# Four graph layers: the adjacency walked in five alternating sweeps of 512x512 tiles, each split once for two layers

## The edit

The adjacency is taken in whole 512x512 tiles of 1 MB (two units each), in one list of 202 tiles for all four layers. Five sweeps alternate between the tiles at and below the diagonal and those above; 54 tiles are split once and multiplied twice, for the layer that ends and for the one that begins, into two of four PSUM banks. A slab's first half of a sum is parked in SBUF (`part`) until the sweep that ends it. Layers 0, 2 and 3 multiply by W after the adjacency: the slab's sum goes through one matmul with W, which also turns it, and h is used as s directly; layer 1 keeps h W first. The identity is added to diagonal tiles by GpSimd. The degree's row pieces are 28 loads of 1 MB. There are no resident tiles: all loads go through seven 1 MB slots. The order of work on each engine is fixed by `plan()`, from planned times of loads and steps. Cut to its core:

```diff
+def tile_order():
+    tiles = []
+    def add(i, c, *jobs, sums=False):
+        tiles.append((i, c, jobs, sums))
+    def first(i):
+        return (0, "part" if i < HELD else "end")
+    for i in range(SLABS):
+        for c in range(i - 1):
+            add(i, c, first(i), sums=True)
+        if i:
+            add(i - 1, i - 1, first(i - 1))
+            add(i, i - 1, first(i), sums=True)
+    for i, c in [(5, 6), (4, 5), (4, 6), (7, 7), (6, 7), (5, 7), (4, 7)]:
+        add(i, c, (0, "end"))
+    for i in (3, 2):
+        for c in range(LAST, i, -1):
+            add(i, c, (0, "end"))
+    for c in (7, 6, 5, 4):
+        add(1, c, (0, "end"), (1, "part"))
+    for c in (3, 2):
+        add(1, c, (0, "end"))
+    for c in (7, 6, 5, 4, 3, 2):
+        add(0, c, (0, "end"), (1, "part"))
+    add(0, 1, (0, "end"))
+    for c in (3, 2):
+        add(1, c, (1, "part"))
+    for i in (2, 3):
+        for c in range(LAST, i, -1):
+            add(i, c, (1, "part"))
+    add(6, 7, (1, "part"))
+    add(0, 1, (1, "end"))
+    add(0, 0, (1, "end"))
+    add(5, 7, (1, "part"))
+    add(1, 1, (1, "end"))
+    add(1, 0, (1, "end"))
+    add(5, 6, (1, "part"))
+    add(4, 7, (1, "part"))
+    for c in (2, 1, 0):
+        add(2, c, (1, "end"))
+    add(4, 6, (1, "part"))
+    add(4, 5, (1, "part"))
+    for c in (3, 2, 1, 0):
+        add(3, c, (1, "end"))
+    for i in range(4, SLABS):
+        add(i, i, (1, "end"))
+        for c in range(i):
+            add(i, c, (1, "end"), (2, "part"))
+    for i in (3, 2, 1):
+        for c in range(i):
+            add(i, c, (2, "part"))
+    for i, c in [(6, 6), (5, 5), (5, 6), (4, 4), (4, 5), (4, 6), (7, 7), (6, 7), (5, 7), (4, 7)]:
+        add(i, c, (2, "end"))
+    for i in (3, 2, 1, 0):
+        add(i, i, (2, "end"))
+        for c in range(LAST, i, -1):
+            add(i, c, (2, "end"), (3, "part"))
+    for i in (4, 5, 6):
+        for c in range(LAST, i, -1):
+            add(i, c, (3, "part"))
+    for i in range(SLABS):
+        for c in range(i, -1, -1):
+            add(i, c, (3, "end"))
+    return tiles
+TILE_ORDER = tile_order()
+SWEEP0 = 1 + max(g for g, t in enumerate(TILE_ORDER) if t[3])
+UNITS = 2 * len(TILE_ORDER)
...
+def plan():
...
+    def split_tile():
...
+        for hh in range(2):
+            u = 2 * g + hh
+            start = max(land["tile", g] + (5.0 if i == c and jobs[0][0] in (0, 2) else 0.0), clock["hi"], pe_end[u - SPLIT] if u >= SPLIT else 0.0)
+            put("ACT", start, "hi", u)
+            clock["hi"] = start + ROUND
+            start = max(clock["hi"], clock["lo"])
+            put("DVE", start, "lo", u)
+            clock["lo"] = start + REST
+            start = max(clock["lo"], clock["pe"], max(ready.get((layer, c), 0.0) for layer, _ in jobs))
+            put("PE", start, "unit", u)
+            clock["pe"] = start + JOB * len(jobs) + SUMS * sums
+            pe_end.append(clock["pe"])
+        freed["tile", g] = clock["lo"]
+        for layer, tag in jobs:
...
+PLAN, SLOT, BEFORE, LONG = plan()
...
+            for n in LOADS:
+                old = BEFORE[n]
+                if old is not None and old[0] == "tile":
+                    sp.wait_ge(lo_ready, 2 * old[1] + 2)
...
+                    src = adj[(i * SLABS + c) * P:(i * SLABS + c + 1) * P, :]
+                else:
+                    at = sum(len(PIECES[i]) for i in range(n[1])) + n[2]
+                    src = adj_rows[at * P:(at + 1) * P, :]
+                sp.dma_start(raw[:, SLOT[n], :], src).then_inc(landed[SLOT[n]], 16)
...
+            def round_unit(u):
+                g, hh = u // 2, u % 2
+                i, c, jobs, _ = TILE_ORDER[g]
+                n = ("tile", g)
+                act.wait_ge(landed[SLOT[n]], 16 * lap(n))
+                if i == c and jobs[0][0] in (0, 2):
+                    act.wait_ge(eye_added, eyes_done(g))
+                if u >= SPLIT:
+                    act.wait_ge(unit_used, u - SPLIT + 1)
+                nc.scalar.copy(hi[:, u % SPLIT, :], raw[:, SLOT[n], hh * UNIT:(hh + 1) * UNIT]).then_inc(hi_ready, 1)
...
+            def rest_of(u):
+                g, hh = u // 2, u % 2
+                dve.wait_ge(hi_ready, u + 1)
+                src = raw[:, SLOT["tile", g], hh * UNIT:(hh + 1) * UNIT]
+                nc.vector.tensor_tensor(lo[:, u % SPLIT, :], src, hi[:, u % SPLIT, :].bitcast(FP32), ALU.subtract).then_inc(lo_ready, 1)
...
+                if name == "sum":
+                    layer, i = which
+                    p, run = post_no(layer, i), (layer, i, "end")
+                    dve.wait_ge(unit_used, 2 * RUNS[run][-1] + 2)
+                    if p >= 2:
+                        dve.wait_ge(turned, p - 1)
+                    bank = acc[BANK[run][0]]
+                    if has_part(layer, i):
+                        dve.wait_ge(parted, count("ACT", "part", layer, i))
+                        nc.vector.tensor_tensor(o_sb[p % 2][:], part[:, i, :], bank[:], ALU.add).then_inc(summed, 1)
+                    else:
+                        nc.vector.tensor_copy(o_sb[p % 2][:], bank[:]).then_inc(summed, 1)
...
+            def unit(u):
+                g, hh = u // 2, u % 2
+                i, c, jobs, sums = TILE_ORDER[g]
+                pe.wait_ge(lo_ready, u + 1)
+                hs, ls = hi[:, u % SPLIT, :], lo[:, u % SPLIT, :]
+                if sums:
+                    if c == 0 and hh == 0 and i >= 3:
+                        pe.wait_ge(rows_summed, i - 2)
                     for t in range(2):
+                        for part_of in (hs, ls):
+                            last = nc.tensor.matmul(row_ps[i % 2], mean_r[:], part_of[:, t * SLAB:(t + 1) * SLAB],
+                                                    start=c == 0 and hh == 0 and t == 0 and part_of is hs,
+                                                    stop=c == i - 1 and hh == 1 and t == 1 and part_of is ls)
+                for layer, tag in jobs:
+                    run = (layer, i, tag)
+                    bank, old = BANK[run]
+                    if run not in started and old is not None:
+                        if old[2] == "part":
+                            pe.wait_ge(parted, count("ACT", "part", *old[:2]))
+                        else:
+                            pe.wait_ge(summed, post_no(*old[:2]) + 1)
+                    if (layer, c) not in known:
+                        pe.wait_ge(s_lo_ready, s_count(layer, c))
+                        known.add((layer, c))
+                    for t in range(2):
+                        j = c * TILES + hh * 2 + t
+                        a, b = hs[:, t * SLAB:(t + 1) * SLAB], ls[:, t * SLAB:(t + 1) * SLAB]
+                        ends = g == RUNS[run][-1] and hh == 1 and t == 1
+                        nc.tensor.matmul(acc[bank][:], s_hi[layer % 2][:, j, :], a, start=run not in started, stop=False)
+                        started.add(run)
+                        nc.tensor.matmul(acc[bank][:], s_hi[layer % 2][:, j, :], b, start=False, stop=False)
+                        last = nc.tensor.matmul(acc[bank][:], s_lo[layer % 2][:, j, :], a, start=False, stop=ends)
+            def turn(layer, i):
...
+                to, src = turned_o(layer, i), o_sb[p % 2]
                 for k in range(TILES):
-                    last = nc.tensor.matmul(o_ps[:, k, :], src(k), ident[:], is_transpose=True, start=k == 0,
-                                            stop=(not own) and k == TILES - 1)
-                if own:
...
+                    if layer == 1:
+                        last = nc.tensor.matmul(to[:, k, :], src[:, k * P:(k + 1) * P], ident[:], is_transpose=True, start=k == 0,
+                                                stop=k == TILES - 1)
+                    else:
+                        last = nc.tensor.matmul(to[:, k, :], src[:, k * P:(k + 1) * P], w[:, layer, :], start=k == 0,
+                                                stop=k == TILES - 1)
+                last.then_inc(turned, 1)
...
+                if name == "eye":
+                    g = which[0]
+                    i, _, jobs, _ = TILE_ORDER[g]
+                    n = ("tile", g)
+                    if jobs[0][0] == 0:
+                        pool.wait_ge(rows_added, i + 1)
+                    else:
+                        pool.wait_ge(landed[SLOT[n]], 16 * lap(n))
+                    for t in range(TILES):
+                        spot = raw[:, SLOT[n], t * (SLAB + P):t * (SLAB + P) + P]
+                        last = nc.gpsimd.tensor_tensor(spot, spot, ident[:], ALU.add)
+                    last.then_inc(eye_added, 1)
...
```

More of the change, by code:

```diff
@@ L33 @@
 SERIES = [1.0 / 11, 1.0 / 9, 1.0 / 7, 1.0 / 5, 1.0 / 3]
[L40 to L79, removed]
@@ L82 @@
[L82 to L101, removed]
@@ L104, in split_order @@
[L104 to L118, removed]
@@ L156 @@
[L156 to L179, removed]
+HELD = 4
@@ new lines, with tile_at, piece_segments @@
+TILE_ORDER = tile_order()
```

(286 more changed lines are left out.)

1023 lines of the change are left out of this document (394 added, 629 removed).

## The computation

```python
# x: 4096 x 128, adj: 4096 x 4096, all float32
h = relu(layernorm(x));  x = x + L0(h);  h = relu(layernorm(x));  x = x + L1(h)
h = relu(layernorm(x));  x = x + L2(h);  h = relu(layernorm(x));  x = x + L3(h)

# L0:  A = adj + I;  D = 1 / sqrt(A.sum(axis=1));  relu((A * D[:, None] * D[None, :]) @ (h @ W) + b)
# L1:  t = logmap0(proj(mobius_add(proj(mobius_matvec(W, h)), proj(expmap0(b)))))   (row by row)
#      s = adj @ t;  proj(expmap0(relu(logmap0(proj(expmap0(s))))))
# L2:  A = adj + I, D as in L0;  ((A * D[:, None] * D[None, :]) @ h) @ W.T + b
# L3:  relu(adj @ (h @ W))
```

## Baseline

| | kernel before |
|---|---|
| three runs, us | 1012.17, 1012.79, 1013.15 |
| span of the profiled execution, us | 1008.7 |
| busy: TensorE matmuls / VectorE / ScalarE / GpSimd, us | 872.3 / 819.5 / 756.9 / 131.5 |
| read from HBM, MB | 267.85 |
| mean rate over the span, GB/s | 268 |
| chain that ended last: TensorE / VectorE / ScalarE / issue | 43% / 25% / 13% / 11% |

### Its profile

One profiled execution on the slowest core, in us unless ns is written; L12 is line 12 of the kernel. 1 busy time (PEld: TensorE's weight loads), 2 busy tenths in 40 slices (PEclk: granted clock), 3 DMA queues, 4 the chain that ended last, 5 costly groups with the idle time before them and its releaser, 6 DMA issues.

```text
span 1008.7 us, 14157 instructions
## 1 busy us (share of the span) xinstructions
PE 872.3 (86%) x3928; PEld 696.9 (69%) x3928; DVE 819.5 (81%) x1486; ACT 756.9 (75%) x1300; POOL 131.5 (13%) x115
## 2 busy tenths in 40 slices
PE   1177898999998875988889897999999999999998
PEld 0156676877776664766667675787777778888886
DVE  3266779887999987878878878888888889998996
ACT  3977875565799867887777887777777788777775
POOL 1011110000143222021222112000000010000000
PEclk9998999999999988999999999999999999999999
DMA  8998886775364553777777776688888888999993
GB/s 342 360 365 345 336 315 226 263 248 199 123 210 144 174 185 126 290 259 261 255 269 265 276 270 209 232 295 289 299 290 292 288 276 290 352 331 357 351 332 141
DMA packets 74257, 270.55 MB, mean 268 GB/s; under 512 B 8032, under 2 KB 8160, under 8 KB 74080
## 3 DMA queue, kind: packets, MB, share of 16 engines
q1 hardware_dynamic: 73056, 267.88, 75.1%
q10 hardware_dynamic: 1152, 2.10, 0.5%
HBM read 267.85 MB, written 2.10 MB: 268 GB/s over the span
## 4 chain that ended last, share of the span: by engine, by line
PE 43%; DVE 25%; ACT 13%; issue 11%; POOL 5%; DMA 1%; DVEq 0%; ACTq 0%; POOLq 0%; SPq 0%
PE acc L1016 13%; DVE lo L648 13%; PE acc L1018 12%; PE acc L1017 12%; ACT hi L423 5%; ACT raw L564 3%; PE m_ps L1053 2%; ACT h L443 2%; PE row_ps L1022 2%; POOL ln_scale L1189 2%; DVE stats L714 2%; DVE diag L662 1%; DVE o_sb L913 1%; POOL rstd L1185 1%; DVE o_sb L912 1%
## 5 line engine op out<-in xcount | busy, mean ns | idle before, releaser
L648 DVE TENSOR_TENSOR lo<-raw,hi 128x1024 fp32r<-128x1024 f32 x434 | 519.8, 1222 | 97.8 <-ACT hi L423 85.4
L423 ACT CAST hi<-raw 128x1024 fp32r<-128x1024 f32 x434 | 448.3, 1051 | 95.3 <-PE acc L1018 77.1
L1016 PE MATMUL acc<-hi,s_hi 128*128 128x512 f32 x1024 | 420.5, 411 | 79.1 <-DVE lo L648 78.4
L1018 PE MATMUL acc<-hi,s_lo 128*128 128x512 f32 x1024 | 406.0, 397 | 0.0
L1017 PE MATMUL acc<-lo,s_hi 128*128 128x512 f32 x1024 | 405.7, 396 | 0.0
L1016 PEld LDWEIGHTS acc<-hi,s_hi 128*128 128x128 f32 x1024 | 195.7, 191 | 147.0 <-DVE lo L648 63.8
L1018 PEld LDWEIGHTS acc<-hi,s_lo 128*128 128x128 f32 x1024 | 195.9, 191 | 43.3
L1017 PEld LDWEIGHTS acc<-lo,s_hi 128*128 128x128 f32 x1024 | 196.4, 192 | 36.6
L443 ACT ACTIVATE h<-x,ln_bias,ln_scale 128x128 f32<-128x128 f32 (+1 forms) x128 | 52.7, 483 | 58.2 <-POOL ln_bias L1191 50.7
L1189 POOL TENSOR_TENSOR ln_scale<-var_eps,minus_half 128x4 f32<-128x4 f32 x24 | 35.7, 1488 | 341.9 <-DVE minus_mean L725 326.7
L648 DVE TENSOR_TENSOR lo<-res,hi 128x1024 fp32r<-128x1024 f32 x64 | 76.1, 1221 | 5.0 <-ACT hi L423 3.9
(11 more groups left out here) (124 smaller groups left out, 629.0 us busy)
## 6 DMA issues: line engine op xcount, KB each, us to landing
raw<-adj_units SPq DMA_DIRECT2D x434, 512.0 KB, 4.9
raw<-adj_row_units SPq DMA_DIRECT2D x42, 512.0 KB, 5.8
res<-adj_units SPq DMA_DIRECT2D x8, 1024.0 KB, 7.8
diag<-adj_units SPq DMA_DIRECT2D x7, 1024.0 KB, 9.7
x<-x_rows SPq DMA_DIRECT2D x1, 2048.0 KB, 7.7
out_rows<-x ACTq DMA_DIRECT2D x8, 256.0 KB, 6.2
w<-weights SPq DMA_DIRECT2D x1, 256.0 KB, 7.9
bias<-biases SPq DMA_DIRECT2D x1, 192.0 KB, 8.0
```

What stands on the lines that cost most here:

```text
L423: nc.scalar.copy(hi[:, slot:slot + 1, :] if len(src.shape) == 3 else hi[:, slot, :], src).then_inc(hi_ready, 1)
L648: last = nc.vector.tensor_tensor(ls, src, hs.bitcast(FP32), ALU.subtract)
L1016: nc.tensor.matmul(acc[bank][:], s_hi[:, j, :], a, start=first and t == 0, stop=False)
L1018: last = nc.tensor.matmul(acc[bank][:], s_lo[:, j, :], a, start=False, stop=last_unit and t == 1)
```

## Measured

The edit cost 2.6% of the run time.

The changed kernel takes 1037.8 us (median of four runs, 1035.77 to 1042.36) against 1012.48 us before: 1.0257 times as long, 95% interval 1.0232 to 1.0281. The forecast was 897 us.

A forecast was written before the change was run, and what follows sets the result against it. It took DMA to bound the first sweep and TensorE the rest: 205 us, 589 for the remaining products, 37 for slab ends, about 14 for layer 1, tail 8, making 853; about 44 for waits gave 897 us, range 855 to 950.

The forecast's parts named there:

- The first sweep takes 205 us, bound by DMA: First sweep: 63 loads at 2.98 us, 188 us, after about 17 us of start, 205 us, bound by DMA.
- About 44 us for waits: Whole kernel: allowance for TensorE's stalls at the hyperbolic chain (26 us lost before), two other layer ends and tiles used once.
- The slab ends cost TensorE 1.2 us each: At the 32 slab ends: the product with W costs TensorE about 1.2 us each, 37 us.
- The price of a product: After the first sweep: 221 tile products, each 12 matmuls at 0.222 us, 589 us.
- The saved splits are not on the path: Last layer: 132 us saved on VectorE and 113 on ScalarE are off the path; elsewhere this only removes waits.
- The rival named: Fixed engine orders: 4 us further hold-up at each of 32 slab ends, 26 more in the chain; about 1050 us; slower, 0.04.
- The rate of 352 GB/s: Start of the kernel before: DMA binds, 0.93 busy at 352 GB/s, about 2.98 us per 1 MB tile.

## Review

### Why the prediction was wrong

**The main cause.** The changed kernel is slower because its first sweep starves for loads although most of its buffers are empty. From 50 to 150 us four of seven 1 MB slots stood free on average, and 2.7 from there to 200 us, while SyncE, which issues in order, waited 140 of these 150 us, each time for one named slot; the plan had given one slot to several loads in a row, each of which had to wait until ScalarE had summed the one before. Naming for each load the slot that is free longest by the planned times, with every engine's order kept, brought the time from 1037.8 to 998.9 us, from 2.6% slower than before to 1.2% faster.

**"The first sweep takes 205 us, bound by DMA".** This step failed. It priced the sweep's 63 loads at the rate that the start of the kernel before had, and so took for granted that the queue is fed. From 50 to 200 us DMA was busy 0.60 of the time at 235 GB/s, and the sweep's last product ended at 269.3 us. With the slots alone named anew the last of the 63 loads landed at 196.0 us, even before the forecast 205, yet the last product ended at 229.3. What ended the sweep was then TensorE, whose work the sum had left out: besides 420 contraction matmuls the sweep has 224 for the row sums. In that kernel, after the last loads, TensorE was busy without a pause (its matmuls come first in the row; clock, DMA share and GB/s stand at the end):

```profile
195.00:229.40 34.40, 34.40 (x155) 28.14 (x154) 23.73 (x26) 19.16 (x27) 6.58 (x5) 1.00 0.61 224
```

**"About 44 us for waits".** A term too small. It took one sparse stretch of the kernel before and charged for the hyperbolic chain only the 26 us in which TensorE was idle there. With the slots named anew and the products with W planned later, leaving out that chain between layers 0 and 1 saved 40.2 us by itself (982.8 to 942.5 us). Idle time undercounts such a stretch: where TensorE waited, its granted clock fell too, 0.90 on average over the stretch with the chain and 0.97 without, and as many matmuls kept TensorE busy 244 us with it and 230 without.

**"The slab ends cost TensorE 1.2 us each".** The product with W was priced as busy time. It also made TensorE wait for VectorE's sum, 34.3 us in 30 waits, since the plan put it straight behind the slab's last matmul. Planning it 2.6 us later, with nothing else changed, saved 16.8 us (1037.8 to 1021.0). The price of a product was also taken a little low: 0.222 us a matmul, a mean over 676 of which 28 are short transposes, where six long ones in a row in the last layer take 1.36 us, 0.227 each; over 2652 matmuls that is 12 us.

**"The saved splits are not on the path".** The prediction said this of the last layer, and that elsewhere they only remove waits. The sum gave these waits no gain of their own, yet they can be large: in the kernel with both repairs (slots named anew, products with W later), splitting every unit that serves two layers twice cost 60.0 us (982.8 to 1042.8), an upper bound, since the second write waits for the first and no order was planned anew. Over a stretch of such units, 64 unit products (224 to 288 of 512; one is six matmuls) took 117.5 us before and 90.0 after. But the rows, before and then after, show that less than half of this is less waiting: TensorE was idle 14.1 us before and 1.6 after, and the other 15 us are busy time, 464 matmuls against 393, since fewer transposes and products with W fall there:

```profile
553.20:670.80 117.60, 103.46 (x464) 80.31 (x463) 94.79 (x163) 91.68 (x161) 18.86 (x18) 0.99 0.72 250
593.70:683.70 90.00, 88.44 (x393) 72.72 (x392) 56.87 (x106) 49.09 (x90) 12.83 (x15) 1.00 0.57 204
```

The last layer, where TensorE was full before, gained nothing: its last 72 unit products took 99.8 us before and 111.7 after, slab ends included.

**The rival named.** The slower side was given as fixed orders that hold TensorE up at every slab end and in the chain, about 1050 us. The time came near that, but by luck, for it came by another route: the fixed plan did it, above all through the slots that it named for the loads (38.9 us) and less through slab ends, which were worth 17 us and not 128.

**What stays open.** With both repairs the kernel takes 982.8 us, 86 above the forecast. The first sweep is 24 of it, the price of a matmul 12, and the chain costs 40, of which the allowance held 26; that makes about 50, and the rest was not taken apart.

### What to carry to other kernels

A buffer slot that is fixed ahead of time is also an order: check, from issue, landing and last read of each load, how many slots stand empty while the issuing queue waits, before you believe a bandwidth sum. If loads are planned by a simulation, choose slots after all free times are known, or the loads whose end is known early will chain through one slot. Work taken off an engine that is not full can still be worth much where it feeds the full one; price it stretch by stretch, by the pace of the products there, and not from the last layer alone.

### What the hardware showed

The rate of 352 GB/s that the prediction took for a full queue was a mean with pauses: in 40 slices of those 80 us (the kernel before, 20 to 100 us) it lay between 145 and 424 GB/s. With slots refilled as they came free, row pieces and tiles of 1 MB kept 421 GB/s for 45 us (the DMA view of the kernel with the slots chosen anew, 50 to 95 us):

```profile
DMA packets 2600, 18.96 MB, mean 421 GB/s; under 512 B 287, under 2 KB 287, under 8 KB 287
```

The Trainium skill, in "DMA: Bandwidth & Descriptors", section "Where 436 GB/s comes from", names a ceiling of 435 GB/s for the ports into SBUF, with which this row agrees; it also says that for HBM to SBUF "the HBM side (~358) binds", and this row, nearly all of it reads from HBM by one core, is above that, as is the 425 GB/s that the same section names for 16 MB. At the rate of this row a load of 1 MB takes 2.49 us of the queue and not 2.98.

The Trainium skill's same page, section "Anatomy of one DMA — SWDGE (gpsimd) path", says that DMA engines do not wait on semaphores and that the issuing sequencer does so before dispatch. The trace agrees: the 130.1 and 10.2 us of wait from 50 to 200 us stand on SyncE's own queue, and DMA was busy only 0.60 of that time.

The granted clock followed TensorE's gaps: 0.82 from 50 to 200 us in the changed kernel, when TensorE was busy 98.3 us, 0.93 in the same window with the slots mended and 130.4 us busy. Near 60 us, with TensorE busy 15.3 us of the 60 before, the granted clock was 0.50 (59 to 62 us), and the chain of waits of the changed kernel steps by 0.43 us a matmul, about twice the 0.23 of the last layer; the two levels are 1.2 and 2.4 GHz:

```profile
59.92 0.43 PE acc L1014
60.35 0.43 PE acc L1011
60.77 0.43 PE acc L1013
```

So waits can cost more than their idle time. With the hyperbolic chain, from 229.5 to 530.4 us, 1038 matmuls kept TensorE busy 244.3 us at a mean clock of 0.90; without it 1036 took 230.2 us at 0.97.
